# The last step and the drain of a fused attention and mixture kernel: base weights rounded later, unit 15 turned into its scores' banks, the last attend between outputs 1 and 2

## The chip, the cores and the metric

The kernel runs on one core of a Trainium2 chip. The metric is the time of one execution in device microseconds (us), as the median of several. Engines: TensorE (PE; PEld is its weight load), VectorE (DVE), ScalarE (ACT), GpSimd (POOL) and SyncE (SP), which issues DMA transfers. Each engine runs its own list of instructions in order, and semaphores order them against one another.

## The reference, cut to what matters

1024 tokens of width 512, 32 heads. Latent attention, residual, layer norm, then a feed-forward part with a base matrix and eight low-rank experts of which two are chosen per token, residual, layer norm.

```python
c_q, c_kv = x @ w_q_down, x @ w_kv_down
scores = (q_nope @ wuk) @ c_kv.T + rope(q_rope) @ rope(k_rope).T      # causal, 32 heads
out = softmax(scores / sqrt(192)) @ c_kv @ wuv @ w_out                 # summed over the heads
x1 = layernorm(x + out)
base = x1 @ W_base.T + b_base
h = x1 @ A.T                                 # 8 experts of rank 16
combine = renormalised top 2 of softmax(x1 @ W_router.T)
y = layernorm(x1 + base + (h * combine) @ B * 2)
```

## The kernel before

**Pairs and units.** The heads are worked in 16 pairs (loop `g`), each in 16 units (loop `u`): one unit is one block of 128 queries of one of the pair's heads. The block of a unit is 0, 0, 1, 1, 2, 2, 3, 3 and then 7, 7, 6, 6, 5, 5, 4, 4, and its scores are 128 x 128 (block + 1) values. In each unit TensorE makes the scores (`score`, L570, three matmuls per piece since every fp32 operand is held as a rounded high part and a low part), VectorE masks them and takes the minimum (`mask_unit`, L1203), and ScalarE takes the exponential (`exponentials`, L893, waits for the mask). Scores of even units are in PSUM banks 0 and 1, of odd ones in 2 and 3, so score u waits for exponential u - 2.

**Turned probabilities.** The attend (L602) needs the probabilities with keys on partitions. Most units ("far") are turned in 32 x 32 squares by VectorE (`turn_far`, L1222) and moved by 12 DMA transfers a batch from SP (`move_far`, L445), with the diagonal squares copied by ScalarE (`keep_first`, L921, `keep_far`, L913) or GpSimd. Units 0 to 3, and in the last pair units 12 to 15 too, are turned by TensorE (`turn`, L590) into a PSUM bank and put down by ScalarE (first piece) and VectorE (second piece) two units later (`put_down`, L880 and L1210). The attend of half 0 of a pair is its first 512 queries, that of half 1 the rest; both accumulate in bank 7. VectorE multiplies the result by the inverse of the sums (`scale_attended`, L1244), which come as rows broadcast by DMA (`write_inverse`, `read_inverse`, L453 to L465, the read waits for the write). ScalarE rounds it (`round_attended`, L931), and the low part is taken by GpSimd, for the very last half by VectorE (`last_rest_of_attended`, L1356). `fuse_out` (L611) multiplies two weight matrices into `n`, and `output` i (L618) makes 128 tokens of the attention's output with it.

**The order of the work** is written out by hand on every engine. What is not in `score` or `turn` hangs on a unit: `filler` (L671) on TensorE, `extra` on ScalarE (L935) and VectorE (L1254). PSUM banks for the small jobs are given out by `plan` (L112): a ring of banks 4, 5, 6, and in the drain (g = 16) the table `LAST_OUT` for the eight outputs. Each job waits until its bank's last user was evicted.

**The last pair (g = 15)** has no next pair to prepare. The attend of its half 0 runs in its own units 13 (two key blocks, after `start_attend0`, L661, which waits for the twelve transfers of the first far batch and the four copies of `keep_first`) and 14. On ScalarE, unit 10 waits for five loads of feed-forward weights (`ld_ffn`, L982) and rounds half of the base weights, unit 11 the other half (L983 to L985); GpSimd takes the low parts much later (L1138 to L1141). The last two of the five loads are the base weights, 1 MB (L513), and the bias row, broadcast to 128 partitions (L514); SP issues them only when the last rotary step of the queries has been done, since they overwrite its tiles.

**The drain** (L746 on for TensorE): `fuse_out`, the turns of units 14 and 15, outputs 0 to 3, the attend of half 1, the wait for the base weights' low parts (L798), two turns of the normalised rows x1, outputs 4 to 7, and then an interleaving of `turn_x1`, `down` (projection to experts' ranks and router) and `base` (first matmuls of the feed-forward part). VectorE (L1328 on): rest of n, put downs, inverse, then for each of the eight tiles add, statistics, aggregate, with `normalise` and other work hung in between. ScalarE (L1009 on): round n, put down unit 14, the last keep copy, put down unit 15, then a square root a tile (L1023) and the copies of turned x1 (`copy_x1`, L1014). When all downs are done, VectorE copies them out (`copy_down`, L1349) and chooses the experts; TensorE does three base tiles meanwhile; then the low-rank part is added, the second layer norm is applied tile by tile and the result goes out.

```python
            for i in range(4):
                output(PAIRS - 1, i, PAIRS)
            start_attend1(PAIRS - 1, PAIRS)
            attend(PAIRS - 1, 1, 0, 8)
...
                if i == 3:
                    normalise(2)
                    scale_attended(PAIRS - 1, 1)
                    normalise(3)
                    last_rest_of_attended()
                elif i not in (0, 4):
                    normalise(i - 1)
```

Of the kernel before, what the change touches and what calls it, by code (L numbers as in the profile page):

```python
# [9 lines left out]
ACT = mybir.ActivationFunctionType  # L10
# [9 lines left out]
PAIRS = H // 2  # L20
# [16 lines left out]
UNF = 16  # L37
# [32 lines left out]
ATT_BANK = 7  # L70
PRE = {"cq0_0": 0, "cq0_1": 1, "m": 4, "ka": 5, "a_0": 6, "b_0": 7, "mask": 4, "cq1_0": 3, "cq1_1": 1, "kb": 5}
LAST_OUT = (0, 1, 2, 3, 7, 4, 0, 1)
X1_BANKS = (5, 6)
HR_BANKS = (2, 3, 0)
HT_BANKS = (6, 2)
# [36 lines left out]
def plan():  # L112


    done, freed, holds, table, ring = 0, {"act": 0, "dve": 0, "raw": 0, "key": 0}, {}, {}, 0
    for g in [None, *range(PAIRS + 1)]:
        if g is None:
            names = list(PRE)
        elif g < PAIRS:
            names = [n for u in range(UNITS) for n in slot_jobs(g, u)]  # L120
        else:
            names = ["n"] + [n for u in range(LAG) for n in slot_jobs(g, u) if n[0] == "t"] + [f"o_{i}" for i in range(T)]
        for name in names:
            if g is None:
                bank = PRE[name]
            elif g == PAIRS and name[0] == "o":
                bank = LAST_OUT[int(name[2])]
            else:
                bank, ring = RING[ring % 3], ring + 1
            who = evictor(name)  # L130
            done += 1
            freed[who] += 1
            table[g, name] = (bank, done, freed[who], holds.get(bank))
            holds[bank] = (who, freed[who])
    return table
# [22 lines left out]
def build(nc, xT, xres, wq_down, wk, qw, ow, tables, ident, ident16, mask16, rank_tab, ffn_w, bias, out):  # L158
    with ExitStack() as ctx:
# [82 lines left out]
        base_w = cos_sin[:, :, :].rearrange("p a s -> p (a s)").rearrange("p (k n) -> p k n", k=KD)  # L242
# [101 lines left out]
        ld_ffn = sem("ld_ffn")  # L344
# [190 lines left out]
        def _(pe):  # L535
# [66 lines left out]
            def attend(n, c, lo, hi):  # L602
                for j in range(lo, hi):
                    s = P * (j - 4 * c) if j > 4 * c else 0
                    for h in range(2):
                        mm = pe.matmul(bank_ps[R * h:R * h + R, ATT_BANK, s:], values[:, j, :], turned_keys(c, h, j),  # L606
                                       start=(j == 0), stop=(j == 4 * c + 3))
                if hi == 4 * c + 4:
                    mm.then_inc(att_done, 1)
# [136 lines left out]
            fuse_out(PAIRS - 1, PAIRS)  # L746
            turn(PAIRS, 0)
            turn(PAIRS, 1)
            for i in range(4):
                output(PAIRS - 1, i, PAIRS)  # L750
            start_attend1(PAIRS - 1, PAIRS)
            attend(PAIRS - 1, 1, 0, 8)


            def output_freed(i):
# [2 lines left out]
            def turn_x1(i):  # L758
                pe.wait_ge(x1_set, i + 1)
                if i >= 2:  # L760
                    pe.wait_ge(x1T_set, i - 1)
                for k in range(KD):
                    mm = pe.transpose(bank_ps[:, X1_BANKS[i % 2], k * P:(k + 1) * P], y[:, i, k * P:(k + 1) * P], id32[:, :])
                mm.then_inc(x1_turned, 1)
# [10 lines left out]
            def base(i):  # L775
                if i < 3:
                    output_freed((4, 5, 7)[i])
                if i == 4:
                    pe.wait_ge(hr_set, 2)
                if i == 5:  # L780
                    pe.wait_ge(hr_set, 3)
                pe.wait_ge(x1T_hi_set, i + 1)
                pe.wait_ge(x1T_lo_set, i + 1)
                for k in range(KD):
                    hi, lo = x1T_hi[i][:, k, :], x1T_lo[i][:, k, :]
                    pe.matmul(ff_banks[i], hi, base_hi[k // 2][:, k % 2, :], start=(k == 0), stop=False)
                    pe.matmul(ff_banks[i], hi, base_lo[k // 2][:, k % 2, :], start=False, stop=False)
                    pe.matmul(ff_banks[i], lo, base_hi[k // 2][:, k % 2, :], start=False, stop=False)
# [6 lines left out]
                pe.matmul(ff_banks[i], hT_lo[:, tokens], up_hi, start=False, stop=True).then_inc(ff_done, 1)  # L795

            pe.wait_ge(ld_ffn, 5 * UNF)
            pe.wait_ge(w_lo_set, 2)  # L798
            turn_x1(0)
            turn_x1(1)  # L800
            for i in range(4, T):
# [5 lines left out]
            down(2)  # L807
            down(3)
            turn_x1(4)
            base(0)  # L810
            turn_x1(5)
            down(4)
# [22 lines left out]
        def _(act):  # L835
# [44 lines left out]
            def put_down(g, u):  # L880

                pair, unit = turned_in(g, u)
                if pair < 0 or far(pair, unit) or evictor(f"t{unit}_0") != "act":
                    return
                if unit == 0 and pair >= 1:
                    act.wait_ge(att_done, 2 * pair - 1)
                if unit == 12 and pair >= 1:
                    act.wait_ge(att_done, 2 * pair)
                o = job(g, f"t{unit}_0")
                n = len(blocks(unit, 0))  # L890
                act.activation(turned(unit, 0), laid(o[:, 0:n * P], n), ACT.Copy).then_inc(act_freed, 1)
# [43 lines left out]
            def extra(g, u):  # L935
                nxt, old = g + 1 < PAIRS, g >= 1
                if g == 0 and u < 2:
                    copy_query(0, 1, u, 0)
                if g == 0 and u == 1:
                    rotary_weights(1)  # L940
                if g == 0 and u == 3:
                    copy_values(0)
                    copy_values(1)
                if g == 0 and u in (4, 5):
                    round_query(0, 1, u - 4)
                if u == 0 and old:
                    round_query(g, 1, 0)
                if u == 2 and nxt:
                    latent_weights(g + 1, g)
                if g == 0 and u == 2:  # L950
                    round_key(1)
                if u == 2 and old:
                    round_query(g, 1, 1)
                if u == 3 and old:
                    round_attended(g - 1, 0)
                    round_n(g - 1, g)
                if u in (4, 5) and nxt:
                    copy_query(g + 1, 0, u - 4, g)
                if u in (5, 6) and nxt:
                    turn_query(g + 1, 0, u - 5)  # L960
                if 9 <= u <= 12:
                    keep_first(g, u - 9)
                if u in (10, 11) and nxt:
                    round_query(g + 1, 0, u - 10)
                if u == 12 and old:
                    round_attended(g - 1, 1)
                if u in (12, 13) and nxt:
                    copy_query(g + 1, 1, u - 12, g)
                if u in (13, 14) and nxt:
                    turn_query(g + 1, 1, u - 13)  # L970
                if u == 13 and g + 2 < PAIRS:
                    rotary_weights(g + 2)
                if u == 14:
                    keep_far(g, (0,))
                if u == 15:
                    keep_far(g, (1, 2))
                if u == 0 and old:
                    keep_far(g - 1, (3,))
                if u == 15 and not nxt:
                    round_attended(g, 0)  # L980
                if g == PAIRS - 1 and u == 10:
                    act.wait_ge(ld_ffn, 5 * UNF)  # L982
                if g == PAIRS - 1 and u in (10, 11):  # L983
                    x = u - 10
                    act.activation(base_hi[x], base_w[:, 2 * x:2 * x + 2, :], ACT.Copy).then_inc(w_hi_set, 1)  # L985

            def round_latent(c):
                for part, hi in enumerate((c1_hi, c2_hh)):
# [21 lines left out]
            put_down(PAIRS, 0)  # L1010
            keep_far(PAIRS - 1, (3,))
            put_down(PAIRS, 1)

            def copy_x1(i):  # L1014
                act.wait_ge(x1_turned, i + 1)
# [5 lines left out]
            for i in range(T):  # L1021
                act.wait_ge(moments_set, i + 1)
                act.activation(thin[0][:, i:i + 1], moments[:, i, 1:2], ACT.Sqrt, bias=eps_sb).then_inc(spread_ready, 1)  # L1023
                if i == 3:
                    round_attended(PAIRS - 1, 1)
                    copy_x1(0)
                    copy_x1(1)
                if i >= 4:
                    copy_x1(i - 2)
            for i in range(T - 2, T):  # L1030
                copy_x1(i)
# [122 lines left out]
        def _(dve):  # L1154
# [208 lines left out]
            for i in range(T):  # L1363
                add_output(i, PAIRS)
                dve.wait_ge(dve_freed, free_at(PAIRS, f"o_{i}"))
                link(dve.bn_stats(stats[:, i, :], y[:, i, :]))
                dve.bn_aggr(moments[:, i, :], stats[:, i, :]).then_inc(moments_set, 1)
                if i == 3:
                    normalise(2)
                    scale_attended(PAIRS - 1, 1)  # L1370
                    normalise(3)
                    last_rest_of_attended()
                elif i not in (0, 4):
                    normalise(i - 1)
                if i == 6:
                    copy_down(0)
# [137 lines left out]
```

## Time and profile before

| | us |
|---|---|
| median of 3 runs | 686.0 |
| lowest, highest | 684.35, 686.81 |
| the profiled execution | 684.68 |
| its span, first to last instruction | 682.9 |
| busy: PE, DVE, ACT, POOL | 649.9, 543.4, 469.6, 436.4 |
| mean granted clock of TensorE | 0.986 |

Times in the profile are counted from the span's start. A row of the timeline is one instruction or several merged ones; in brackets stands how long its engine was idle before it and what released it. The granted clock is given as a share of full speed: 1.00 is 2.4 GHz, 0.50 is 1.2 GHz. The last pair runs from about 574 to 617, the drain from there to the end.

### The profile page before, as it was taken

The page shows a single profiled execution, that of the slowest core. Times are in us where ns is not written, and L with a number is a line of the kernel's source. Part 1 is how long each engine was busy: PE and PEld are TensorE (multiplying, and loading weights), DVE is VectorE, ACT ScalarE, POOL GpSimd, SP SyncE. Part 2 cuts the span into 40 slices and gives each one's busy share as a digit, 9 for nine tenths or more (in the row PEclk, how much of TensorE's full clock was granted, in tenths as well). Part 3 has the DMA queues.
Part 4 walks back from the last instruction along what each step waited for, and adds up shares of the span by engine and source line. Part 5 has one row for each costly group of instructions (what it writes and reads, how often), then busy time and mean ns, then how long its engine had stood idle before and what let it go on. Part 6 is the DMA issues. An engine that isn't in the chain of part 4 may idle for free.

```text
span 682.9 us, 11062 instructions
## 1 busy us (share of the span) xinstructions
PE 649.9 (95%) x3215; PEld 445.3 (65%) x3215; DVE 543.4 (80%) x1209; ACT 469.6 (69%) x1008; POOL 436.4 (64%) x390
## 2 busy tenths in 40 slices
PE   7977999999999999999999999999999999978995
PEld 3555676676667676767676766666666766554974
DVE  1598788888888888878888888888888888858675
ACT  2367777686859595958677777868595958565524
POOL 1007959686777868695959595868777686403551
PEclk9998999999999999999999999999999999999999
DMA  8465748375656656574837483747566555751003
GB/s 307 127 176 137 186 129 195 110 180 155 168 167 147 188 136 186 128 200 113 212 96 206 109 201 102 190 133 184 151 154 182 142 153 132 226 135 30 1 1 123
DMA packets 91514, 102.37 MB, mean 150 GB/s; under 512 B 13888, under 2 KB 74688, under 8 KB 91200
## 3 DMA queue, kind: packets, MB, share of 16 engines
q1 hardware_dynamic: 85696, 93.81, 51.6%
q10 hardware_dynamic: 5760, 7.87, 4.0%
q8 instruction: 26, 0.43, 0.3%
q14 instruction: 32, 0.26, 0.1%
HBM read 35.83 MB, written 2.23 MB: 56 GB/s over the span
## 4 chain that ended last, share of the span: by engine, by line
PE 57%; POOL 14%; ACT 7%; DMA 7%; issue 6%; DVE 5%; SPq 3%; ACTq 0%; POOLq 0%; DVEq 0%
PE bank_ps L606 14%; PE bank_ps L583 8%; PE bank_ps L587 6%; PE bank_ps L585 6%; DMA swp<-raw 5%; POOL swp L1079 5%; POOL raw L1083 5%; POOL raw L1080 4%; PE bank_ps L721 2%; PE bank_ps L629 2%; SPq L451 2%; PE bank_ps L631 2%; PE bank_ps L630 2%; ACT far_sb L910 2%; PE bank_ps L564 2%
## 5 line engine op out<-in xcount | busy, mean ns | idle before, releaser
L1207 DVE CUSTOM_DVE_ANT_0 bank_ps<-bank_ps,maskrow 128x128 f32<-128x128 f32 (+7 forms) x256 | 194.7, 761 | 81.6 <-PE bank_ps L587 80.1
L910 ACT ACTIVATE far_sb<-bank_ps,low_col 128x1024 f32<-128x1024 f32 (+3 forms) x128 | 122.1, 954 | 90.3 <-DVE low_col L1207 90.2
L606 PE MATMUL bank_ps<-turned,values 128*64 128x512 f32 (+3 forms) x768 | 140.7, 502 | 2.0 <-ACT turned L926 2.0
L583 PE MATMUL bank_ps<-key_hi,q_hi 128*128 128x512 f32 (+5 forms) x384 | 123.2, 375 | 9.8 <-ACT far_sb L910 5.9
L1225 DVE STREAM_TRANSPOSE far_sb<-far_sb 128x1024 f32<-128x1024 f32 (+3 forms) x124 | 127.9, 1041 | 0.0
L583 PEld LDWEIGHTS bank_ps<-key_hi,q_hi 128*128 128x128 f32 x384 | 66.6, 190 | 74.0 <-issue 37.8
L1090 POOL TENSOR_TENSOR q_lo<-raw,q_hi 128x512 fp32r<-128x512 f32 x60 | 76.7, 1290 | 59.5 <-ACT q_hi L865 58.1
L1079 POOL TENSOR_TENSOR swp<-swp,cos_sin 64x512 f32<-64x512 f32 x60 | 76.8, 1280 | 59.0 <-DMA swp<-raw 53.4
L585 PE MATMUL bank_ps<-key_lo,q_hi 128*128 128x512 f32 (+5 forms) x384 | 110.8, 343 | 0.0
L587 PE MATMUL bank_ps<-key_hi,q_lo 128*128 128x512 f32 (+5 forms) x384 | 110.7, 342 | 0.0
L606 PEld LDWEIGHTS bank_ps<-turned,values 128*64 128x64 f32 x768 | 50.1, 137 | 72.8 <-issue 66.1
L1252 DVE TENSOR_TENSOR y<-y,bank_ps 128x512 f32<-128x512 f32 x128 | 81.6, 667 | 2.3 <-PE bank_ps L631 2.2
L1083 POOL TENSOR_TENSOR raw<-raw,swp 64x512 f32<-64x512 f32 x60 | 76.5, 1275 | 4.7
L1080 POOL TENSOR_TENSOR raw<-raw,cos_sin 64x512 f32<-64x512 f32 x60 | 76.8, 1280 | 0.0
L585 PEld LDWEIGHTS bank_ps<-key_lo,q_hi 128*128 128x128 f32 x384 | 71.1, 189 | 6.5 <-issue 0.2
L587 PEld LDWEIGHTS bank_ps<-key_hi,q_lo 128*128 128x128 f32 x384 | 71.0, 189 | 5.0
L919 ACT ACTIVATE turned<-far_sb 32x1024 f32<-32x1024 f32 x64 | 67.7, 1057 | 3.8 <-issue 1.0
L1096 POOL TENSOR_TENSOR att_lo<-att,att_hi 128x512 fp32r<-128x512 f32 x31 | 40.1, 1295 | 46.3 <-ACT att_hi L933 46.3
L910 ACT ACTIVATE far_first<-bank_ps,low_col 128x384 f32<-128x384 f32 (+1 forms) x64 | 41.1, 642 | 33.7 <-DVE low_col L1207 33.7
L629 PE MATMUL bank_ps<-n_hi,att_hi 128*128 128x512 f32 x128 | 52.6, 411 | 2.1 <-ACT att_hi L933 2.1
L1106 POOL COPY turned<-far_sb 32x768 f32<-32x768 f32 x60 | 49.4, 823 | 3.6
L865 ACT ACTIVATE q_hi<-raw 128x512 fp32r<-128x512 f32 x64 | 40.5, 633 | 15.5 <-POOL raw L1083 10.3
(166 smaller groups left out, 1106.2 us busy)
## 6 DMA issues: line engine op xcount, KB each, us to landing
turned<-far_sb SPq DMA_DIRECT2D x192, 128.0 KB, 2.9
turned<-far_sb SPq DMA_DIRECT2D x180, 96.0 KB, 2.2
turned<-far_first SPq DMA_DIRECT2D x192, 56.0 KB, 2.0
qw_sb<-in_qw SPq DMA_DIRECT2D x16, 576.0 KB, 4.0
ow_sb<-in_ow SPq DMA_DIRECT2D x16, 576.0 KB, 5.6
att<-inv_rows SPq DMA_DIRECT2D x64, 128.0 KB, 3.3
swp<-raw ACTq DMA_DIRECT2D x120, 64.0 KB, 2.5
y<-in_x SPq DMA_DIRECT2D x1, 2048.0 KB, 12.5
```

What stands on the lines that cost most here:

```text
L583: pe.matmul(o, q_hi[:, h, qs], key_hi[:, h, keys], start=True, stop=False)
L585: pe.matmul(o, q_hi[:, h, qs], key_lo[:, h, keys], start=False, stop=False)
L587: mm = pe.matmul(o, q_lo[:, h, qs], key_hi[:, h, keys], start=False, stop=True)
L606: mm = pe.matmul(bank_ps[R * h:R * h + R, ATT_BANK, s:], values[:, j, :], turned_keys(c, h, j), start=(j == 0), stop=(j == 4 * c + 3))
L910: act.activation(o, scores, ACT.Exp, scale=-1.0, bias=low_col[:, u:u + 1], accum_out=sum_col[:, u // 8, column(u):column(u) + 1]).then_inc ...
L1079: pool.tensor_tensor(swp[rows, c, :], swp[rows, c, :], cos_sin[rows, 1, cols], ALU.mult).then_inc(rope_set, 1)
L1080: pool.tensor_tensor(raw[rows, c, h, :], raw[rows, c, h, :], cos_sin[rows, 0, cols], ALU.mult).then_inc(rope_set, 1)
L1083: pool.tensor_tensor(raw[rows, c, h, :], raw[rows, c, h, :], swp[rows, c, :], ALU.add).then_inc(rope_set, 1)
L1090: pool.tensor_tensor(q_lo[:, h, cols], raw[:, c, h, :], q_hi[:, h, cols].bitcast(F32), ALU.subtract).then_inc(q_lo_set, 1)
L1207: dve.tensor_tensor_reduce(out=o, in0=o, in1=maskrow[:, S - width(u):], scale=-SCALE, scalar=BIG, op0=ALU.add, op1=ALU.min, accum_out=low_ ...
L1225: dve.transpose(far_probs(u), far_probs(u)).then_inc(far_turned, 1)
L1252: dve.tensor_tensor(y[:, i, :], y[:, i, :], o, ALU.add).then_inc(dve_freed, 1)
```

## The change

It does four things. On ScalarE the two copies of the base weights, with their wait, move from units 10 and 11 of the last pair to behind the last put-down of the drain. The turned scores of unit 15 go to banks 2 and 3, where unit 15's scores were, instead of to the next two of the ring. On TensorE the attend of half 1 comes between outputs 1 and 2, and the wait for the low parts of the base weights moves to just ahead of `base(0)`. On VectorE tiles 0 and 1 are normalised and half 1 is scaled behind tile 1's moments, its low part comes behind tile 2's, and from tile 3 on each step normalises the tile before; ScalarE rounds half 1 behind the second square root and copies x1 from tile 2 on.

```diff
+LAST_TURNED = (2, 3)
...
             elif g == PAIRS and name[0] == "o":
                 bank = LAST_OUT[int(name[2])]
+            elif g == PAIRS and name[:3] == "t15":
+                bank = LAST_TURNED[int(name[4])]
...
-            for i in range(4):
+            for i in range(2):
                 output(PAIRS - 1, i, PAIRS)
             start_attend1(PAIRS - 1, PAIRS)
             attend(PAIRS - 1, 1, 0, 8)
+            for i in range(2, 4):
+                output(PAIRS - 1, i, PAIRS)
...
             pe.wait_ge(ld_ffn, 5 * UNF)
-            pe.wait_ge(w_lo_set, 2)
             turn_x1(0)
...
             turn_x1(4)
+            pe.wait_ge(w_lo_set, 2)
             base(0)
...
-                if g == PAIRS - 1 and u == 10:
-                    act.wait_ge(ld_ffn, 5 * UNF)
-                if g == PAIRS - 1 and u in (10, 11):
-                    x = u - 10
-                    act.activation(base_hi[x], base_w[:, 2 * x:2 * x + 2, :], ACT.Copy).then_inc(w_hi_set, 1)
...
             put_down(PAIRS, 1)
+            act.wait_ge(ld_ffn, 5 * UNF)
+            for x in range(2):
+                act.activation(base_hi[x], base_w[:, 2 * x:2 * x + 2, :], ACT.Copy).then_inc(w_hi_set, 1)
...
-                if i == 3:
+                if i == 1:
                     round_attended(PAIRS - 1, 1)
-                    copy_x1(0)
-                    copy_x1(1)
-                if i >= 4:
+                if i >= 2:
                     copy_x1(i - 2)
...
-                if i == 3:
-                    normalise(2)
+                if i == 1:
+                    normalise(0)
+                    normalise(1)
                     scale_attended(PAIRS - 1, 1)
-                    normalise(3)
+                if i == 2:
                     last_rest_of_attended()
-                elif i not in (0, 4):
+                if i >= 3:
                     normalise(i - 1)
```

## Rows read from the trace of the kernel before

**Rows 1.** The page, part 1: busy time, share of the span and instructions.

```profile
PE 649.9 (95%) x3215; PEld 445.3 (65%) x3215; DVE 543.4 (80%) x1209; ACT 469.6 (69%) x1008; POOL 436.4 (64%) x390
```

**Rows 2.** The chain of waits in order of time: start, us, what.

```profile
592.05 8.18 DMA swp<-in_bias
```

**Rows 3.** Timeline, units 11 to 13 of the last pair: start, us, engine, instruction, [idle before].

```profile
598.23 1.09 DVE L1207 CUSTOM_DVE_ANT_0 bank_ps<-bank_ps,maskrow 128x896 f32<-128x896 f32 x1
...
600.25 1.06 ACT L985 ACTIVATE c_hi<-cos_sin 128x1024 fp32r<-128x1024 f32 x1 [1.82 <-DMA swp<-in_bias]
...
600.95 0.97 DVE L1207 CUSTOM_DVE_ANT_0 bank_ps<-bank_ps,maskrow 128x768 f32<-128x768 f32 x1 [0.60 <-PE bank_ps L587]
601.22 0.99 ACT L910 ACTIVATE far_sb<-bank_ps,low_col 128x896 f32<-128x896 f32 x1
...
602.35 0.62 PE L583 MATMUL bank_ps<-key_hi,q_hi 128*128 128x384 f32 x2 [1.44 <-ACT far_sb L910]
...
604.89 0.57 ACT L926 ACTIVATE turned<-far_first 32x448 f32<-32x448 f32 x1
...
605.72 3.16 PE L606 MATMUL bank_ps<-turned,values 128*64 128x512 f32 x8 [2.04 <-ACT turned L926]
```

**Rows 4.** Busy time by stretch: PE, PEld, DVE, ACT, POOL, granted clock, DMA share, GB/s.

```profile
603.00:603.50 0.50, 0.50 (x4) 0.36 (x3) 0.00 (x0) 0.50 (x1) 0.00 (x0) 1.00 0.00 0
...
605.70:608.90 3.20, 3.18 (x9) 0.91 (x9) 0.01 (x1) 1.30 (x3) 1.27 (x1) 0.53 0.41 103
...
633.40:636.60 3.20, 3.20 (x10) 2.52 (x9) 3.02 (x9) 0.30 (x1) 1.42 (x2) 0.50 0.02 5
```

**Rows 5.** Timeline, the first part of the drain.

```profile
618.22 1.27 POOL L1096 TENSOR_TENSOR att_lo<-att,att_hi 128x512 fp32r<-128x512 f32 x1 [10.75 <-ACT att_hi L933]
...
619.57 0.74 PE L598 MATMUL bank_ps<-id,far_sb 128*128 128x128 f32 x5 [1.02 <-DVE n_lo L1242]
...
620.85 1.28 ACT L1023 ACT_TABLE_LOAD   x1
...
621.68 0.69 DVE L1252 TENSOR_TENSOR y<-y,bank_ps 128x512 f32<-128x512 f32 x1
...
621.80 2.39 POOL L1140 TENSOR_TENSOR c_ll<-cos_sin,c_lo 128x1024 fp32r<-128x1024 f32 x1
...
622.98 5.81 PE L606 MATMUL bank_ps<-turned,values 128*64 128x512 f32 x32
...
623.23 0.65 DVE L1252 TENSOR_TENSOR y<-y,bank_ps 128x512 f32<-128x512 f32 x1
623.34 0.30 ACT L1023 ACTIVATE turned<-turned 128x1 f32<-128x1 f32 x1 [1.21 <-DVE turned L1367]
...
625.37 0.68 DVE L1252 TENSOR_TENSOR y<-y,bank_ps 128x512 f32<-128x512 f32 x1
```

**Rows 6.** Timeline, from the scaling of half 1 to output 4.

```profile
629.72 0.68 DVE L1247 TENSOR_TENSOR att<-att,bank_ps 128x512 f32<-128x512 f32 x1
...
631.09 0.69 DVE L1360 TENSOR_TENSOR att_lo<-att,att_hi 128x512 fp32r<-128x512 f32 x1
...
631.88 0.47 PE L629 MATMUL bank_ps<-n_hi,att_hi 128*128 128x512 f32 x1 [2.07 <-ACT att_hi L933]
```

**Rows 7.** The chain of waits, downs 2 and 3 and the copy behind the downs.

```profile
639.20 1.88 PE bank_ps L771 x16
...
649.36 0.45 DVE turned L1353
```

**Rows 8.** The tile `far_first` from 592 to 610: its transfers and their landing.

```profile
L451 SPq DMA_DIRECT2D turned<-far_first x12: 596/600/2022, 592.6 to 601.2; - x12
...
DMA to landing us min/median/max: 1.9/2.8/5.4
```

**Rows 9.** The tile `att`: landing over the whole kernel, then from 618 to 632.

```profile
DMA to landing us min/median/max: 2.7/3.3/7.2
...
DMA to landing us min/median/max: 2.8/2.8/2.9
```

## The prediction

> **What bounds the kernel now.** I read the page's busy shares, then the chain of waits in order of time, then the timeline of the last step and of the drain, and last the granted clock by stretch. TensorE is busy 95% of the span [rows 1], so whatever stops it late in the kernel is time. Only the last pair (pair 15) and the drain are touched. There the views show two gaps of TensorE, each followed by a stretch at half clock.
>
> *Gap A.* ScalarE copies the base weights in units 10 and 11, and the first copy waits for the last of five loads, the bias row, which was issued at 592.05 and took 8.18 us [rows 2]. ScalarE stands 1.82 us until 600.25 for it [rows 3]. Its exponential of unit 11 then starts at 601.22, though its mask had begun at 598.23. TensorE waits 1.44 us for that exponential (602.35), then 2.04 us for a piece that ScalarE puts down at 604.89, and starts the attend of half 0 only at 605.72 [rows 3]. That attend runs at a granted clock of 0.53 [rows 4]: 3.16 us for eight matmuls [rows 3], which at full clock would be 3.16 x 0.53 = 1.7 us.
>
> *Gap B.* In the drain TensorE does outputs 0 to 3 and then the attend of half 1 (622.98, 5.81 us) [rows 5]. VectorE, meanwhile, has add, statistics and normalise of four tiles in its order ahead of the scaling, which comes at 629.72. TensorE stands 2.07 us until output 4 can start at 631.88 [rows 6], and runs at 0.50 from 633.4 to 636.6 [rows 4]. From there the chain runs through TensorE to the copy at 649.36 on which the router starts [rows 7]. What is won before 649.36 is therefore won at the end, as the router, the base matmuls and the output drain behind it are not changed.
>
> **Part 1: the copies leave units 10 and 11.** Two copies of 1.06 us and a wait of 1.82 us leave ScalarE before unit 12. The mask takes 1.09 us and its reading and handing on some 0.2, so the exponential of unit 11 starts at 599.5 and ends, with its reading, 1.1 us later at 600.6. Score 12 is on TensorE until 600.9, so score 13 follows without a gap. The exponential of unit 12 starts when its mask is done, at 600.95 + 1.1 = 602.05, and takes 1.05; the piece put down behind it takes 0.58, to 603.68. The attend starts 0.25 later, as before (605.47 to 605.72): at 603.93, which is **1.79 us** earlier. It also waits for twelve transfers. The last of them was issued at 601.2, and landing takes 1.9 to 5.4 us, median 2.8 [rows 8]: 603.1 to 606.6. From 603.0 to 603.5 the DMA engines carry nothing [rows 4], so I take it as landed in time and keep 606.6 for the range. No queue is passed: no DMA is moved, and SP issues the same twelve from the same moment.
>
> What follows up to 611 waits for TensorE alone (ScalarE and VectorE both idle), so the shift goes on to exponential 15 and to the ScalarE chain behind it. **The clock here:** the new gap is 600.9 + 1.2 to 603.93, some 1.8 us. One of 2.04 us led to half clock, one of 1.44 us did not [rows 3]. The bounds are 0 and 3.16 − 1.7 = 1.45 us; the new gap lies between both rows, so I take half, **0.7 us**.
>
> The Trainium skill says in "TensorE: Matmul & The Clock Gate", section "What's actually happening", that the array's default is the throttled state and that activity releases it. By the rows the two half-clock stretches follow thin activity, so the trace agrees. The same page ("What you observe" and the lines behind it) says that the count is free-running and the penalty differs between runs of a kernel. By that the clock terms here and below would be present in some executions only, and the sum would lie between a gain of 3.1 and one of 6.3 us.
>
> **Part 2: the copies behind the last put-down.** They now stand at 620.85, where ScalarE loads the table for the square root [rows 5]: 2 × 1.06 us, then 1.28 for the table, so the first square root (0.30) is at 624.3 instead of 623.34. Queued behind are the second root (624.9) and the rounding of half 1. VectorE waits for the roots with its first two normalises: 624.6 to 626.0. The scaling cannot start before the attend ends (626.9, part 4), so 0.9 us of slack hides all this; without the cover each microsecond would cost one. On POOL the two low parts (2.39 each) start when the copies are done, end by about 627 and are wanted by the first base matmuls at 638: nothing. The wait for them moves past outputs and downs; it was satisfied before too.
>
> The Trainium skill's "ScalarE: Activation LUTs", section "What ACT_TABLE_LOAD costs", gives a drain of about 1.38 us beside the load. The trace shows only the load, 1.28 us, and no root close enough behind it to tell. By the page the scaling would start at 627.4 instead of 627.0 and the sum would be 0.4 us smaller.
>
> **Part 3: unit 15 turned into banks 2 and 3.** Its transposes waited 1.02 us for VectorE's low part of n, to 619.57 [rows 5]. They now follow those of unit 14 at 618.55. Their eviction by ScalarE is in order behind a keep copy and ends at 620.8, where the table load begins, so that gives nothing. VectorE's share and the inverse behind it come 0.7 us earlier, and output 0 starts when POOL's low part is there (618.22 + 1.27 = 619.5, so 619.6, where the transposes had ended at 619.57 + 0.74 = 620.3). Outputs 2 and 3 now wait for those evictions, which are 6 us old by then: nothing.
>
> **Part 4: the attend between outputs 1 and 2.** Two outputs, of 0.7 us each (four ran from 620.3 to 622.98), end at 621.0 to 621.1, just after the eviction at 620.8. The attend runs 621.1 to 626.9 instead of 622.98 to 628.8. VectorE has by then done two tiles (1.55 us each, 621.68 to 623.23) and two normalises (0.62 each, the difference to 625.37) and waits. It scales 626.98 to 627.66 instead of at 629.72. Then come add, statistics and aggregate of tile 2 (1.8 with the wait for output 2) and the low part, 629.45 to 630.14. Output 4 starts at 630.24 against 631.88: **1.64 us**. ScalarE's rounding (627.7 to 628.3) is covered. TensorE meanwhile does outputs 2, 3 and the first two turns of x1 until 629.5, so its gap is 0.75 us, less than any that a slow stretch followed. The half-clock stretch (3.2 us at 0.50, with a little ahead at 0.92) then falls away: **1.7 us**, bounds 0 and 1.7.
>
> **What is late next.** VectorE now owes normalises 2 and 3: tile 3 and tile 4 take 2.17 each, tile 5 takes 1.55, and its moments are ready at 636.05, as in the kernel before (the same to 0.1 us). A root (0.3) and a copy of x1 (0.6, an estimate from the copies of 1024 columns in 1.06) later, at 637.0, down 3 may start. TensorE at its own pace would be there at 636.8: the middle of the sixteen matmuls of downs 2 and 3, 640.1 [rows 7], is 8.2 us behind output 4's old start, less 1.7 for the slow stretch, counted from 630.24. So **0.3 us** is given back at worst. Downs 4 to 7 and the last turns find their inputs ready, as before.
>
> **Sum** against the profiled execution: −1.79 − 0.7 − 1.64 − 1.7 + 0.3 = **−5.5 us**. That execution took 684.68 us, 682.9 of it span, so 679.2. It was 1.3 us faster than the median of the runs shown, 686.0; against that median I forecast **680.5**.
>
> **The rivals.** A measurement of this kernel can tell about 0.3%, 2.1 us, from no change.
>
> *The clock gives nothing* (14%). The new gap of 1.8 us still brings half clock in A, and one of 0.75 us plus the wait of 0.3 does in B. For it: nothing in these views says what the gate wants beyond two slow stretches. Against: 1.44 us passed without one. Only the path is left: −1.79 − 1.64 + 0.3 = −3.1, so 682.9.
>
> *A landing takes the place of the waits* (10%). The scaling needs the inverse of half 1. Over the kernel such transfers land in 2.7 to 7.2 us, median 3.3 [rows 9]. The second read is issued at about 622.8 now. At the median it is there at 626.1, hidden by 0.8. At 7.2 it is 630.0, 3.0 later than the forecast scaling, and the gap keeps its slow stretch: −2.5 − 1.64 + 3.0 + 0.3 = −0.8, so 685.2, no change. Against: in the drain itself the two reads landed in 2.8 to 2.9 us [rows 9].
>
> *Slower* (3%). The same place, but with the price of the bias row, a broadcast too: 8.18 us [rows 2]. The inverse is there at 631.0, and VectorE, in order, holds the adds from tile 2 on behind it. Output 4 starts 4.0 later than forecast, after TensorE stood 4.7 us, with two slow stretches where the kernel before has one (+1.7), and A wins its path alone: −1.8 − 1.64 + 4.0 + 1.7 + 0.3 = +2.6, so 688.6. It decides from a landing of about 7.7 us on. Against it: the bias row went out behind 1 MB of base weights, the inverse has the queues for itself.
>
> **How the numbers follow.** The forecast and its near variants have 73%, the three rivals the rest. The low end is every clock term in full, −6.3, with the spread of the runs: 679.0. The high end passes the rival of the clock and reaches towards that of the landing: 683.8. Faster by over 0.3% means under 683.9: the forecast and the clock rival, 0.86 with what lies at the edge taken off. Within 0.3%: the landing and the edge, 0.11. Slower: 0.03.
>
> **What would show it.** In the changed profile: no wait of ScalarE for the bias row; attend of half 0 at about 603.9 and 1.7 or 3.2 us long; unit 15's transposes directly behind unit 14's; attend of half 1 starting 1.9 us earlier in the drain's own count; scaling directly at its end; output 4 some 0.7 us behind the turns; at most one half-clock stretch after 600 us and before the end of TensorE's work; the span about 677.4. The forecast is wrong if the scaling waits for the inverse or the roots, or if a slow stretch stands behind 629.

## The result

The changed kernel takes 678.88 us (median of six, 678.35 to 679.77) against 684.54 us (median of six, 684.01 to 686.81) for the kernel before: ratio 0.9909, 95% interval 0.989 to 0.9927. The profiled executions are 678.74 and 684.68 us, their spans 676.9 and 682.9 us. The forecast was 680.5 us, in a range from 679.0 to 683.8: right in sign and roughly in size, and 0.12 us outside the range at its low end. The six runs of before contain the three that the forecast went by. Measured again later, beside other kernels, the changed kernel took 680.44 us, inside the range, with a ratio of 0.9942 (0.9923 to 0.9962). Both intervals say faster by more than 0.3%; they hardly overlap and don't agree on how much.

**Gap A after the change.** Timeline of the changed kernel, units 11 to 13 of the last pair, as [rows 3]:

```profile
599.36 1.01 ACT L915 ACTIVATE far_sb<-bank_ps,low_col 128x896 f32<-128x896 f32 x1 [1.04 <-DVE low_col L1208]
...
603.00 0.57 ACT L931 ACTIVATE turned<-far_first 32x448 f32<-32x448 f32 x1
...
603.83 1.72 PE L609 MATMUL bank_ps<-turned,values 128*64 128x512 f32 x8 [1.96 <-ACT turned L931]
```

ScalarE now waits for the mask and no longer for the bias row, that the first bracket of TensorE in [rows 3] (1.44 us) is gone, and that the second (2.04) is still there, with 1.96. The eight matmuls take 1.72 us instead of 3.16. The granted clock by stretch, to be held against [rows 4] (same columns):

```profile
603.80:605.50 1.70, 1.67 (x9) 0.59 (x9) 0.51 (x1) 1.31 (x3) 1.19 (x1) 1.00 0.31 110
626.90:630.00 3.10, 3.09 (x15) 2.59 (x16) 2.96 (x7) 2.19 (x5) 1.39 (x2) 1.00 0.02 5
```

Both stretches are at 1.00 now, that is 2.4 GHz, where before they were at 0.53 and 0.50.

**The drain after the change.** Timeline of the changed kernel, against [rows 5, 6]:

```profile
617.32 1.06 ACT L1015 ACTIVATE c_hi<-cos_sin 128x1024 fp32r<-128x1024 f32 x1
...
617.86 5.81 PE L609 MATMUL bank_ps<-turned,values 128*64 128x512 f32 x32
...
619.34 1.28 ACT L1026 ACT_TABLE_LOAD   x1
...
620.63 0.48 ACT L1026 ACTIVATE turned<-turned 128x1 f32<-128x1 f32 x2
620.78 2.36 POOL L1141 TENSOR_TENSOR c_ll<-cos_sin,c_lo 128x1024 fp32r<-128x1024 f32 x1
...
621.16 2.27 DVE L1347 TENSOR_SCALAR y<-y,turned 128x512 f32<-128x512 f32 x1
...
624.00 0.68 DVE L1248 TENSOR_TENSOR att<-att,bank_ps 128x512 f32<-128x512 f32 x1
...
624.60 0.69 DVE L1253 TENSOR_TENSOR y<-y,bank_ps 128x512 f32<-128x512 f32 x1
...
626.15 0.66 DVE L1361 TENSOR_TENSOR att_lo<-att,att_hi 128x512 fp32r<-128x512 f32 x1
...
626.91 0.47 PE L632 MATMUL bank_ps<-n_hi,att_hi 128*128 128x512 f32 x1 [0.78 <-issue]
```

The attend starts 5.12 us earlier than in [rows 5], the scaling 5.72 us earlier and output 4 4.97 us earlier than in [rows 6]. One row was not foreseen at all: the first normalise takes 2.27 us instead of 0.55, while GpSimd subtracts (L1141, 620.78 to 623.14). Behind output 4 the chain of waits of the changed kernel reads:

```profile
628.43 0.93 DVE y L1347
...
633.11 0.29 ACT turned L1026
633.40 0.49 ACT far_sb L1019
633.94 1.19 PE bank_ps L776 x8
...
643.43 0.45 DVE turned L1354
```

It runs through VectorE's tiles 2 to 5, a root and a copy of x1 to down 3 at 633.94, where TensorE stood 0.37 us, and only then through TensorE to the copy at 643.43.

Where the 6.0 us of span came from, from the two profiled executions:

| stretch | before | after | change |
|---|---|---|---|
| attend of pair 14 (untouched part) starts | 590.37 | 590.26 | -0.11 |
| attend of half 0 starts | 605.72 | 603.83 | -1.78 more |
| exponential 14 (score 14 and the attend at full clock) | 611.20 | 607.67 | -1.64 more |
| output 4 starts | 631.88 | 626.91 | -1.44 more |
| copy behind the downs | 649.36 | 643.43 | -0.96 more |
| end | 682.9 | 676.9 | -0.07 more |

The -0.96 us are a slow stretch of about 1.6 us less, and about 0.6 us more around the start of down 3.

### The profile page after: what moved, and what is told of

Its sections match the earlier page's. It is cut to its first block, busy times and chain, and to the rows that moved or that the text cites. A ratio compares the mean times of both kernels' runs of the same rounds, so it can differ in the third digit from the quotient of the medians.

```text
span 676.9 us, 11062 instructions
## 1 busy us (share of the span) xinstructions
PE 646.9 (96%) x3215; PEld 443.7 (66%) x3215; DVE 543.9 (80%) x1209; ACT 468.2 (69%) x1008; POOL 436.4 (64%) x390
## 4 chain that ended last, share of the span: by engine, by line
PE 74%; POOL 8%; ACT 5%; DVE 5%; DMA 4%; issue 4%; ACTq 0%; POOLq 0%; SPq 0%; DVEq 0%
PE bank_ps L609 17%; PE bank_ps L586 11%; PE bank_ps L588 8%; PE bank_ps L590 8%; PE bank_ps L632 3%; DMA swp<-raw 3%; PE bank_ps L633 3%; PE bank_ps L634 3%; POOL swp L1080 3%; POOL raw L1084 3%; POOL raw L1081 3%; PE bank_ps L724 2%; PE bank_ps L567 2%; PE bank_ps L569 2%; PE bank_ps L568 2%
## 5 line engine op out<-in xcount | busy, mean ns | idle before, releaser
L915 ACT ACTIVATE far_sb<-bank_ps,low_col 128x1024 f32<-128x1024 f32 (+3 forms) x128 | 121.7, 951 | 92.6 <-DVE low_col L1208 92.5
L609 PE MATMUL bank_ps<-turned,values 128*64 128x512 f32 (+3 forms) x768 | 139.3, 498 | 2.0 <-ACT turned L931 2.0
```

What stands on the lines that cost most here:

```text
L915: act.activation(o, scores, ACT.Exp, scale=-1.0, bias=low_col[:, u:u + 1], accum_out=sum_col[:, u // 8, column(u):column(u) + 1]).then_inc ...
```

## The experiments

The untouched part of the kernel moves from execution to execution: the attend in unit 8 of the last pair starts between 589.32 and 592.64 us in the profiled executions. A term of 1 us is therefore better read in the *tail*, the span less the start of that attend: 92.5 us before (682.9 - 590.37), 86.6 changed (676.9 - 590.26), 86.7 when the changed kernel was profiled again (679.3 - 592.64). A tail is that of one execution, and a slow stretch of 1.6 us is in some executions and not in others; so a tail says which terms that execution had, and the medians say how much a change is worth.

**The copies alone.** The kernel before with:

```diff
-                if g == PAIRS - 1 and u == 10:
-                    act.wait_ge(ld_ffn, 5 * UNF)
-                if g == PAIRS - 1 and u in (10, 11):
-                    x = u - 10
-                    act.activation(base_hi[x], ...)
...
             put_down(PAIRS, 1)
+            act.wait_ge(ld_ffn, 5 * UNF)
+            for x in range(2):
+                act.activation(base_hi[x], ...)
```

> The kernel before with the copies of the base weights alone moved behind the last put-down. Theory: the bias row's wait cost 1.8 us of path and the slow stretch behind it 1.6 us, so the attend of half 0 starts at about 603.8 at full clock and the drain starts 3.5 us earlier; the drain keeps its gap and its slow stretch. Total -3.5 us if GpSimd's two low parts, which now run beside VectorE's first normalises, do not disturb them; -2.5 us or less gain if a normalise takes 2 us instead of 0.55 while GpSimd subtracts, since here VectorE's chain up to the scaling is on the path. Rival (the two copies, 2.1 us, only change place): about -1.5 us.

Measured: 683.37 us (12 runs) against 684.08 (29 runs), ratio 0.9992 (0.9974 to 1.001): nothing that the runs can tell, and less than either gain that the theory names, as the interval ends at 1.8 us. Tail 681.4 - 590.84 = 90.6, 2.0 us below before: more than the runs bear out, since the profile of before had its slow stretch at A. Its timeline:

```profile
604.42 1.72 PE L606 MATMUL bank_ps<-turned,values 128*64 128x512 f32 x8 [1.98 <-ACT turned L926]
...
621.38 2.36 POOL L1138 TENSOR_TENSOR c_ll<-cos_sin,c_lo 128x1024 fp32r<-128x1024 f32 x1
...
621.95 2.07 DVE L1344 TENSOR_SCALAR y<-y,turned 128x512 f32<-128x512 f32 x1
...
628.28 0.68 DVE L1245 TENSOR_TENSOR att<-att,bank_ps 128x512 f32<-128x512 f32 x1
```

Gap A is won: 13.6 us from the untouched attend to that of half 0, as in the changed kernel, at full clock. Then 1.5 us are lost in one instruction, since VectorE's chain to the scaling is on the path here. The slow stretch behind output 4 is still there, as its clock by stretch shows:

```profile
630.40:633.80 3.40, 3.35 (x8) 2.65 (x9) 1.80 (x4) 1.69 (x4) 2.52 (x2) 0.54 0.02 5
```

**The copies back.** The changed kernel with the same lines moved the other way.

> The changed kernel with the copies and their wait back in units 10 and 11. Theory: it loses what part A won, +3.5 us against the changed kernel, so about -2.4 us against the kernel before: attend of half 0 at 605.7 at half clock for 3.2 us, no slow stretch in the drain, first normalise 0.55 us. Rival (the parts overlap and each alone gives most of the gain): -4 us or better.

Measured: 682.74 us against 684.08, ratio 0.9974 (0.9959 to 0.9989). Tail 680.4 - 590.06 = 90.3, 2.2 us below before and 3.7 above changed. Timeline:

```profile
600.24 1.06 ACT L990 ACTIVATE c_hi<-cos_sin 128x1024 fp32r<-128x1024 f32 x1 [2.12 <-DMA swp<-in_bias]
...
605.70 3.25 PE L609 MATMUL bank_ps<-turned,values 128*64 128x512 f32 x8 [2.04 <-ACT turned L931]
...
624.05 0.55 DVE L1349 TENSOR_SCALAR y<-y,turned 128x512 f32<-128x512 f32 x1
```

The theory holds: the bias row's wait and the slow attend are back, the first normalise is short again. So in these profiles the copies are worth 3.7 us of tail beside the new order and 2.0 without it. The medians of the same group of runs give 3.2 (against ring_banks, below) and 0.7.

**The attend's order alone.** As the kernel before that, and unit 15 in the ring's banks again.

> The kernel before with the attend of half 1 between outputs 1 and 2 and the new order on VectorE and ScalarE, copies in units 10 and 11, ring's banks. Theory: only the drain's terms: path 1.2 us, slow stretch 1.7 us, less 0.5 us of waits: -2.2 us against before, output 4 at about 630.5. Rival (the clock term of the drain is not tied to the gap): a slow stretch remains behind output 4 and the gain is 0.7 us or less.

Measured: 682.95 us against 684.08, ratio 0.9978 (0.9961 to 0.9994). That is 1.1 us in the medians; the interval, 0.4 to 2.7 us, holds the 2.2 us expected and the rival's 0.7 too. The profiled execution was the fastest of the twelve (679.78 us, tail 678.0 - 589.67 = 88.3):

```profile
599.18 1.06 ACT L988 ACTIVATE c_hi<-cos_sin 128x1024 fp32r<-128x1024 f32 x1 [1.43 <-DMA swp<-in_bias]
...
604.64 1.72 PE L607 MATMUL bank_ps<-turned,values 128*64 128x512 f32 x8 [2.05 <-ACT turned L929]
```

It had gaps of 1.05 and 2.05 us at A and no slow stretch there, nor one in the drain. Of the 4.2 us by which its tail is shorter than before's, 0.4 are a bias row that was issued and landed earlier, 1.6 the slow stretch that A was spared, and the other 2.2 are the drain's, as the theory has it. The rival's remaining stretch behind output 4 isn't in this profile.

**Unit 15 in the ring's banks.**

```diff
-            elif g == PAIRS and name[:3] == "t15":
-                bank = LAST_TURNED[int(name[4])]
```

> The changed kernel with unit 15 turned into the ring's banks again. Theory: the transposes wait about 1 us for the low part of n; output 0 starts 0.5 us later and the inverse is written 0.7 us later, the attend of half 1 starts 0.3 to 0.5 us later, so the time is 0.3 to 0.5 us above the changed kernel's (-5.5 against before). Rival (nothing on the path, since ScalarE's eviction sets the attend's start): no difference, -6.0.

Measured: 679.52 us, ratio 0.9925 (0.9903 to 0.9947). Tail 677.0 - 590.09 = 86.9, 0.3 us above changed, at the edge of what was expected; the runs can't tell 0.3 us from the rival's nothing. Output 4 starts 36.87 us behind the untouched attend instead of 36.65. The wait is there again, as in [rows 5]:

```profile
615.84 0.73 PE L599 MATMUL bank_ps<-id,far_sb 128*128 128x128 f32 x5 [0.99 <-DVE n_lo L1241]
```

This kernel is the copies and the attend's order together, both in the ring's banks, and was measured beside each of the two alone, against the same 29 runs of before: ratios 0.9992 (copies), 0.9978 (order), 0.9925 (both). Apart they add up to 0.3%, together they give 0.75%, with an interval of about 0.2% to either side of each.

**The changed kernel again.** No edit; it was measured side by side with the next three kernels, so that they can be held against it.

> The changed kernel as it is, to stand beside the next three on the same chip and to show whether a half-clock stretch ever follows the gap of 1.96 us at unit 13. Theory: about -5 to -6 us against before, most runs without such a stretch.

Measured: 680.44 us (8 runs) against 684.54 (23 runs), ratio 0.9942 (0.9923 to 0.9962): the gain is 4.1 us here where it was 5.7 before, and the two intervals only just meet. The profiled execution took 681.12 us and agrees with the first one part by part, behind an untouched part that ended 2.4 us later: the same gap at A at full clock, and the same long first normalise. The other seven runs have no profile, so whether most were free of a slow stretch stays open.

```profile
606.21 1.73 PE L609 MATMUL bank_ps<-turned,values 128*64 128x512 f32 x8 [1.95 <-ACT turned L931]
```

```profile
620.81 2.38 POOL L1141 TENSOR_TENSOR c_hh<-cos_sin,c_hi 128x1024 fp32r<-128x1024 f32 x1 [2.48 <-ACT c_hi L1015]
623.14 2.36 POOL L1141 TENSOR_TENSOR c_ll<-cos_sin,c_lo 128x1024 fp32r<-128x1024 f32 x1
623.52 2.26 DVE L1347 TENSOR_SCALAR y<-y,turned 128x512 f32<-128x512 f32 x1
```

**GpSimd out of the normalises' way.** The changed kernel with GpSimd's second subtraction waiting for two normalises (shown), and then copies_alone with it waiting for one:

```diff
                 pool.wait_ge(w_hi_set, x + 1)
+                if x == 1:
+                    pool.wait_ge(x1_set, 2)
```

> The changed kernel, with GpSimd's second low part of the base weights waiting for the first two normalises. Theory (a normalise stands while GpSimd's subtraction runs): the first normalise takes 0.55 us instead of 2.27, the scaling of half 1 starts right at the attend's end, 0.3 us earlier, and output 4 and the end with it: -0.3 us against the changed kernel. Rival (the 2.27 us come from something else, as the table load or the square root beside it): the normalise stays above 2 us.

> The kernel before with the copies moved, and GpSimd's second low part waiting for the first normalise. Theory: in copies_alone the normalise of 2.07 us lay on VectorE's chain to the scaling and took back 1.5 us; here it takes 0.55, the scaling comes 2.9 us earlier than in the kernel before, and the time is 1.5 us below copies_alone, about -2.2 us against before. Rival (what copies_alone won was lost to the clock): no better than -0.9.

The first: 679.76 us beside 680.44 for the changed kernel (ratios to before 0.994 and 0.9942), tail 677.5 - 590.85 = 86.6: no gain that shows. Its timeline:

```profile
621.76 0.55 DVE L1349 TENSOR_SCALAR y<-y,turned 128x512 f32<-128x512 f32 x1
...
623.10 2.38 POOL L1143 TENSOR_TENSOR c_ll<-cos_sin,c_lo 128x1024 fp32r<-128x1024 f32 x1 [1.69 <-DVE y L1349]
...
624.34 0.69 DVE L1250 TENSOR_TENSOR att<-att,bank_ps 128x512 f32<-128x512 f32 x1 [1.38 <-PE bank_ps L609]
...
625.22 0.69 DVE L1255 TENSOR_TENSOR y<-y,bank_ps 128x512 f32<-128x512 f32 x1 [0.19 <-PE bank_ps L634]
```

The mechanism is as the theory says (0.55 us, and the scaling 0.25 us earlier against the untouched attend), the gain isn't: the add of tile 2 now waits 0.19 us for output 2. The delay had been hidden.

The second: 682.4 us against 684.54, ratio 0.9969 (0.9952 to 0.9985). That is the 2.2 us expected against before, and too much for the rival. Tail 679.0 - 589.32 = 89.7, 0.9 us below copies_alone where 1.5 were expected, as the wait helps one normalise and the subtraction then meets the next:

```profile
620.41 0.55 DVE L1346 TENSOR_SCALAR y<-y,turned 128x512 f32<-128x512 f32 x1
621.10 2.37 POOL L1140 TENSOR_TENSOR c_ll<-cos_sin,c_lo 128x1024 fp32r<-128x1024 f32 x1 [1.22 <-DVE y L1346]
622.58 1.17 DVE L1346 TENSOR_SCALAR y<-y,turned 128x512 f32<-128x512 f32 x1
```

1.52 us won and 0.62 given back: the 0.9.

**The copies where they were, with a wait of their own.** The changed kernel with the copies in units 10 and 11, the base weights under their own semaphore, and GpSimd's low parts of them ahead of that of half 0 (cut, shown against copies_back; the later waits for all five loads now ask for four):

```diff
-                    act.wait_ge(ld_ffn, 5 * UNF)
+                    act.wait_ge(ld_base, UNF)
...
-            rest_of_attended(PAIRS - 1, 0)
-
             for x in range(2):
                 pool.wait_ge(w_hi_set, x + 1)
...
+            rest_of_attended(PAIRS - 1, 0)
```

> The changed kernel with the copies back in units 10 and 11, but waiting for the base weights alone, under a semaphore of their own, and GpSimd's low parts taken before the drain. Theory (the wait for the bias row made gap A, not the copies): no wait at unit 10, the attend of half 0 starts at 604.1, 0.3 us later than in the changed kernel; the first root comes 2 us earlier and no normalise is held; in all 0 to -0.4 us against the changed kernel. Rival (the copies themselves cost 2.1 us on ScalarE's path there): 605.9 and slow clock, +2 us or more.

Measured: 681.37 us beside 680.44 (ratios 0.9956 and 0.9942, not to be told apart), tail 678.2 - 591.00 = 87.2, 0.6 above changed where 0 to 0.4 below was expected.

```profile
599.67 1.06 ACT L991 ACTIVATE c_hi<-cos_sin 128x1024 fp32r<-128x1024 f32 x1 [0.61 <-DMA cos_sin<-in_ffn]
...
605.13 1.72 PE L610 MATMUL bank_ps<-turned,values 128*64 128x512 f32 x8 [2.04 <-ACT turned L932]
```

The rival's 2 us don't come, so it was mainly the wait and not the copies; but the base weights themselves land 0.6 us too late, so a wait remains that the theory had at none, and the kernel is no better.

**A longer gap.** The changed kernel with one of the two copies at unit 12 (cut):

```diff
+                if g == PAIRS - 1 and u == 12:
+                    act.wait_ge(ld_ffn, 5 * UNF)
+                    act.activation(base_hi[0], ...)
                 if 9 <= u <= 12:
                     keep_first(g, u - 9)
```

> The changed kernel with the first of the two base copies in unit 12, ahead of the piece that the attend of half 0 waits for; the second stays behind the last put-down. Theory (single gaps of 2 us pass at full clock, the slow stretch of the kernel before followed two gaps close together): TensorE's one gap grows from 1.96 to 3.0 us; the path is 1.06 us longer, and if idle time decides, whether it comes in one gap or two, a slow stretch follows, 1.6 us more: +1.1 or +2.7 us against the changed kernel. Rival (what counts is only the number of gaps): full clock in each execution, +1.1.

Measured: 681.57 us against 685.15, ratio 0.9933 (0.9911 to 0.9955), from which nothing can be told against the changed kernel, which wasn't measured beside it. Tail 681.0 - 591.75 = 89.2, 2.6 above changed: the theory's 2.7.

```profile
606.27 2.38 PE L609 MATMUL bank_ps<-turned,values 128*64 128x512 f32 x8 [2.90 <-ACT turned L931]
```

```profile
606.80:610.20 3.40, 3.40 (x14) 1.96 (x11) 0.00 (x0) 0.76 (x2) 1.23 (x1) 0.56 0.55 127
```

One gap is enough, then; the rival, full clock in each execution, falls. Whether the longer gap made the stretch likelier one profile can't say: the next kernel has one behind a gap of 1.98 us.

**The last low part on GpSimd.** The changed kernel with `rest_of_attended(PAIRS - 1, 1)` on GpSimd behind the base weights' low parts, and without VectorE's `last_rest_of_attended()`.

> The changed kernel with the last low part of the attended half taken by GpSimd (1.27 us) instead of by VectorE (0.66 us, behind tile 2's moments). Theory (behind output 4 VectorE's chain sets the start of down 3, which stands 0.37 us): output 4 starts up to 0.2 us later, VectorE is 0.66 us ahead from tile 3 on, down 3 does not wait, -0.3 us against the changed kernel. Rival (TensorE's own pace sets it): +0.1 us.

Measured: 680.54 us against 685.15, ratio 0.9928 (0.991 to 0.9947). Tail 678.9 - 590.67 = 88.2, 1.6 above changed, and all of that is a slow stretch:

```profile
604.22 1.97 PE L609 MATMUL bank_ps<-turned,values 128*64 128x512 f32 x8 [1.98 <-ACT turned L931]
```

```profile
605.40:608.60 3.20, 3.20 (x14) 2.43 (x11) 0.47 (x1) 0.10 (x2) 0.56 (x1) 0.53 0.37 85
```

Nothing was changed ahead of this. A single gap of 1.95 to 2.04 us passed at full clock in seven other profiles; one of 1.98 us was followed by half clock here. The change itself brought nothing: GpSimd's subtraction of x1 (629.76 to 631.05) now meets a normalise, which takes 1.54 us (629.80), and down 3 stands 0.51 us where the theory had no wait.

No version tried beats the changed kernel.

## Why the prediction was wrong, point by point

- **The anchor failed, and it is most of the miss.** The sum, -5.5 us, was worked out against an execution of 684.68 us and then set against the median of three runs, 686.0. With six runs that median is 684.54, so 1.46 of the 1.62 us between 680.5 and 678.88 are the anchor. Against the profiled execution the forecast was 679.2, with 678.74 measured. That this is close is in part luck: the clock term of A was 0.94 us too small, and part 4, the slow stretch and what is given back were together 0.6 us too favourable. With the six runs the range would have begun lower too, at about 677.5 by the same working. The three runs reached from 684.35 to 686.81, and the profile's own execution stood near their low end: that should have gone into the centre, or into the low end of the range. That the profiled execution lay so near the medians of before measured since (684.54, 684.08, 684.54 and 685.15) was luck too, which three runs can't show.
- **The clock term of part 1 was mis-sized.** I took half of 1.45 us, 0.7; it gave 1.64, as score 14 behind the attend ran slow before as well. This is the largest error among the terms of the sum. That the term isn't in every execution was right (pool_rest), that half was the likely share wasn't: of the eight profiles with a gap of about 2 us and none above 0.22 ahead of it, counting the changed kernel twice, seven ran through at full clock. The kernel before need not pay the term each time either: attend_alone, whose code up to here is that of before, ran through at full clock. So 1.64 is what this pair of profiles shows, not a price of every execution.
- **The path of part 1 was right:** 1.79 us forecast, 1.78 measured, and the transfers landed in time.
- **Part 2 missed a mechanism.** "0.9 us of slack hides all this" held for the table load and the roots (first root forecast 3.4 us behind the last put-down's end, and it came 3.3 behind). It overlooked that GpSimd's subtractions now fall on the normalises: 1.72 us more for the first. The slack, 1.38 us where no normalise is held (pool_second_later), took most of it, the scaling came 0.33 us behind the attend's end, and output 2 hid the rest. Without the new order the same collision costs 1.5 us (copies_alone). That is 1.5 of the 1.7 us by which the parts don't add: 2.0 and 2.2 us of tail apart, 5.9 together. The collision could have been read beforehand. In the trace of the kernel before one normalise meets GpSimd's subtractions of x1 and takes 1.21 us (the lines are in the last section).
- **Part 3** gave the 0.2 to 0.3 us that the profile of ring_banks loses without it. Output 0 started 0.36 us behind the end of GpSimd's low part where I had allowed 0.1. Why is open: the profile names a put-down of VectorE (L1221) as what released it, which is not among output 0's waits in the code, and output 4 of pool_rest started 0.11 us behind GpSimd's end (627.37 + 1.27 to 628.75).
- **Part 4:** 1.44 us against 1.64, about the 0.26 us more at output 0. The slow stretch behind output 4 fell away, as forecast: 1.6 us.
- **What is late next:** down 3, as forecast, but about 0.6 us are given back instead of 0.3. Two more normalises are held while GpSimd subtracts: 0.93 us instead of 0.55 (628.43, in the chain above, ahead of down 3) and 1.04 (633.16, behind the moments that down 3 waits for).
- **The rivals:** the inverse never held the scaling. The clock rival, that both slow stretches stay, happened in no profile of the changed kernel; its half at A happened once, in pool_rest.

## What to carry to other kernels

When work is moved to another place on one engine, follow what it releases: the two copies were hidden where they went, but the subtractions that they trigger on a third engine met VectorE's normalises and cost 1.5 us where nothing covered them. Parts of a change that pass for small or nothing alone can be worth their full price together, when one makes the slack that the other uses up. And a difference worked out inside one execution belongs on that execution; with three runs 2.5 us apart, the median is no better an anchor.

## What the runs showed of the hardware

**VectorE's normalise stands while GpSimd subtracts.** The 128 x 512 fp32 `tensor_scalar` takes 0.55 us alone and 2.27, 2.07, 1.54, 1.17, 1.04 or 0.93 us when a GpSimd `tensor_tensor` was running at its start; in the changed kernel it ended at 623.43, 0.29 us after GpSimd's end. One that began only 0.18 us before GpSimd's end (630.99 in the changed kernel) still took 0.55. The trace of the kernel before has such a case too:

```profile
639.21 2.69 POOL L1144 TENSOR_TENSOR q_hi<-far_sb,key_hi 128x512 fp32r<-128x512 f32 x2 [4.40 <-ACT key_hi L1019]
...
639.56 1.21 DVE L1346 TENSOR_SCALAR y<-y,turned 128x512 f32<-128x512 f32 x1
```

The Trainium skill says in "SBUF — State Buffer", section "Who interferes with whom", that a `tensor_scalar` in a two-port mode and GpSimd share one pair of ports, that whoever comes first holds it for the whole instruction and the other stands. The trace agrees, as a held normalise ends 0.28 or 0.29 us behind GpSimd's instruction whether it took 0.93 or 2.27 us; that the port is the reason is the page's, the runs show the times.

**The table load has no pause behind it.** It began at 619.34, 0.02 us behind the last copy's end, it ended at 620.62, and the root began at 620.63. The Trainium skill's "ScalarE: Activation LUTs", section "What ACT_TABLE_LOAD costs", adds a drain of about 1.38 us to a switch; none of it stands before the load or between load and root here, so the measured 1.28 us is the price, and the 0.4 us that the prediction worked out from the page did not come.

**Half clock after an idle of 2 us at A differs between executions.** A gap of 1.95 to 2.04 us (with none, or one of 0.22 us, ahead of it) was followed by full clock in seven profiles and by half clock, for some 3 us, in one. Two gaps close together went both ways too: 1.05 and 2.05 us at full clock (attend_alone), 1.44 and 2.04 (before, [rows 3]) and 1.77 and 2.04 (copies_back) at half. The one gap of 2.90 us was followed by half clock. Ahead of output 4 the profiles fall apart cleanly: a gap of 2.07, 2.70 or 3.54 us (before, copies_alone_pool, copies_alone) was followed by half clock each time, one of 0.65 to 0.78 us in none of the nine others. Each stretch at A cost 1.6 us of path. Why the same gap falls one way or the other these runs leave open.
